# Held expert outputs, earlier likely tiles and new places around the last pair in a graph layer with routed experts

## The edit

The number of slots stays 109. The four extra slots for likely tiles (tiles that are probably, not surely, full) come with the list of the fifteenth pair instead of the last but one; a slot for which no tile is full runs on zero rows. Expert tiles are begun every 14 steps instead of every 16.5, so 84 are begun before the steps end, and all places of a tile's parts stand in a table. Three tiles (`BETWEEN`) have places of their own among the last pair's layers; the tiles behind them begin at step 36 of that pair. The last pair's layers have the pace of the others. The add of a tile comes 27 steps after its start instead of 23. The outputs of six tiles (6, 20, 34, 48, 62, 76) are not added but stored to memory; they are loaded into the gather buffers when the last edge step is through, and added during the last pair's layers. 103 slots instead of 102 run without a branch. In the second layer DVE's normalisation takes four operations of 128x256 with the scale and shift folded in, instead of two of 128x256 and two of 128x512, and DVE reads a window's columns into registers four steps earlier.

The diff, cut; left out are the semaphores, the waits by `added_before` in place of the slot number, and `at + pace * n` becoming `at + n` on every engine:

```diff
-LAST_MOE = 44
-MOE_EVERY = 16.5
+AMONG = 36
+MOE_EVERY = 14
 TAIL_EVERY = 6
-LAST_PACE = 0.8
 MAYBE = 4
+MAYBE_FROM = 14
+SPARE = 2
+HELD = 6
 SCATTERED = 2
+Spots = namedtuple("Spots", "turn scale up0 gelu0 up1 gelu1 down0 down1 out add")
+EVEN = Spots(0, 1, 3, 5, 5, 7, 8, 11, 13, 27)
+TAIL = Spots(0, 1, 3, 5, 4.5, 6.5, 11, 12.5, 14, 15)
+BETWEEN = (Spots(1, 1.5, 6, 8.5, 12.5, 13.5, 18.2, 18.4, 26.5, 27.5),
+           Spots(12.7, 14, 18.6, 20.5, 18.8, 22.5, 29.2, 29.4, 33, 34),
+           Spots(26.5, 27.5, 29.6, 31.5, 35.5, 36.2, 37, 38.5, 40.5, 41.5))
...
+        self.upto = [n + MAYBE if q >= MAYBE_FROM else n for q, n in enumerate(self.upto)]
         self.upto[-1] = self.upto[-2] + final
         self.NS = self.NQ - SCATTERED
         self.sorted_upto = [0] + [p[-1] + 1 for p in self.pairs[:self.NS]]
         self.SLOTS = self.upto[-1]
-        self.SURE = self.SLOTS - 3 - MAYBE
+        self.SURE = self.SLOTS - MAYBE - SPARE
         self.new = [b - a for a, b in zip([0] + self.upto, self.upto)]
-        self.pair_of, self.moe_beat, self.tail = [], [], []
+        self.pair_of, self.spots = [], []
+        last = self.beat[-1]
+        between = list(BETWEEN)
+        at = 0
         for q in range(self.NQ):
             for k in range(self.new[q]):
-                at = self.beat[q] + (LAST_MOE if q == self.NQ - 1 else FIRST_MOE if q < self.NS else LATE_MOE)
-                if self.moe_beat:
-                    at = max(at, self.moe_beat[-1] + (TAIL_EVERY if self.moe_beat[-1] >= self.ET else MOE_EVERY if k else 12))
+                at = max(at + MOE_EVERY, self.beat[q] + (FIRST_MOE if q < self.NS else LATE_MOE))
                 self.pair_of.append(q)
-                self.moe_beat.append(at)
-                self.tail.append(at >= self.ET)
+                if at < self.ET - 3 and between:
+                    self.spots.append(Spots(*(at + s for s in EVEN)))
+                elif between:
+                    self.spots.append(Spots(*(last + s for s in between.pop(0))))
+                    after = last + AMONG
+                else:
+                    self.spots.append(Spots(*(after + s for s in TAIL)))
+                    after += TAIL_EVERY
+        early = [j for j in range(self.SLOTS) if self.spots[j].add < self.ET]
+        self.held = [early[(2 * n + 1) * len(early) // (2 * HELD)] for n in range(HELD)]
+        self.held_beat = [last + 4 + 4 * n for n in range(HELD)]
...
+                if j in plan.held:
+                    yield plan.spots[j].out + 7
+                    k = plan.held.index(j)
+                    sp.wait_ge(s_yw, j + 1)
+                    sp.dma_start(kept[k * P:(k + 1) * P, :], y_sb[:, j % 2, :]).then_inc(s_kept, 16)
+            def bring_back(k):
+                yield ET + 0.5 + k
+                if k == 0:
+                    sp.wait_ge(s_partial, ET)
+                    sp.wait_ge(s_kept, 16 * HELD)
+                sp.dma_start(gathered[:, k, :], kept[k * P:(k + 1) * P, :]).then_inc(s_back[k], 16)
...
-                            yield at + (48 if q < NQ - 1 else 31) + 2 * i + c
+                            yield at + (48 if q < NQ - 1 else 36.5) + 2 * i + c
...
+            def others_done(j):
+                if j == 0:
+                    pool.wait_ge(s_pad, 16)
+                else:
+                    pool.wait_ge(s_added, 16 * plan.added_before(j))
+                if late:
+                    pool.wait_ge(s_late, 16 * late)
...
             def tile_out(j):
-                yield plan.moe_beat[j] + (15 if plan.tail[j] else 23)
-                add_outputs(j)
-            weave([pair(q) for q in range(NS, NQ)] + [tile_out(j) for j in range(plan.SURE)], step, ET)
+                nonlocal newest
+                yield plan.spots[j].add
+                if j not in plan.held:
+                    add_outputs(j)
+                newest = j + 1
+            def late_out(k):
+                nonlocal late
+                yield plan.held_beat[k]
+                pool.wait_ge(s_back[k], 16)
+                others_done(newest)
+                pool.indirect_dma_start(out, bass.IndirectOffsetOnAxis(ap=held_to[:, k:k + 1], axis=0), gathered[:, k, :], None,
+                                        compute_op=ALU.add).then_inc(s_late, 16)
+                late = k + 1
...
-                    yield edge_steps(i) + 1
+                    yield edge_steps(i) - 3
                     lo = dve.value_load(cols[0:1, i:i + 1], min_val=0, max_val=(AGG - 1) * D)
                     hi = dve.value_load(cols[0:1, W + i:W + i + 1], min_val=0, max_val=(AGG - 1) * D)
+                    yield edge_steps(i) + (1 if i < W - 1 else -0.5)
...
-                chain(normalise(sec, sec, 1))
-                chain(dve.tensor_tensor(per_pair(second[:, wide], m), per_pair(second[:, wide], m), over_tiles(g2_row, m), ALU.mult))
-                chain(dve.tensor_tensor(per_pair(second[:, wide], m), per_pair(second[:, wide], m), over_tiles(beta2_row, m), ALU.add))
-                yield at + pace * 22
+                yield at + 21
+                dve.wait_ge(s_var, 4 * q + 2)
+                for i in range(m):
+                    ins = dve.scalar_tensor_tensor(out=sec[i], in0=sec[i], scalar=n_moments[:, 2 * i:2 * i + 1], in1=g2_row, op0=ALU.subtract, op1=ALU.mult)
+                chain(ins)
+                dve.wait_ge(s_dev, 4 * q + 2)
+                chain(dve.reciprocal(n_rstd[:, 0:m], n_rstd[:, 0:m]))
+                for i in range(m):
+                    ins = dve.scalar_tensor_tensor(out=sec[i], in0=sec[i], scalar=n_rstd[:, i:i + 1], in1=beta2_row, op0=ALU.mult, op1=ALU.add)
+                chain(ins)
+                yield at + 22
...
+                yield at + 36.5 if q == NQ - 2 else at + 39
...
+                target = held_to[:, plan.held_before(j):plan.held_before(j) + 1] if j in plan.held else goes_to[:, one]
```

More of the change, by code:

```diff
@@ L1 @@
+from collections import namedtuple
 from contextlib import ExitStack
@@ L64, with held_before, added_before @@
 class Plan:
+    def held_before(self, j):
+        return sum(h < j for h in self.held)
+    def added_before(self, j):
+        return j - self.held_before(j)
     def __init__(self, nodes, edges, experts):
@@ L125, in gnn_moe @@
     stage = [nc.dram_tensor(f"sorted_rows{i}", (3 * P, ROW), F32, kind="Internal").ap() for i in range(2)]
+    kept = nc.dram_tensor("kept_outputs", (HELD * P, D), F32, kind="Internal").ap()
     queue = nc.dram_tensor("expert_queues", (E * CAP + P, ROW), F32, kind="Internal").ap()
@@ L152, in gnn_moe @@
         views = []
-        for width in (P, P, 2 * P, P, 1, 1, W, W, E, E, E * E, E, SLOTS - plan.upto[-2]):
+        for width in (P, P, 2 * P, P, 1, 1, W, W, E, E, E * E, E, max(plan.new)):
             views.append(const[:, at:at + width])
@@ L216, in gnn_moe @@
         pad = sb("pad", [P, ROW])
+        held_to = sb("held_to", [P, HELD], I32)
         x_in = sb("x_in", [P, X_RING, ROW])
@@ L260, in gnn_moe @@
             "slot_rows_turned", "slot_rows_scaled", "up_ready", "gelu_ready", "down_ready", "down_biased", "slot_output_weighted", "slot_output_added"))
+        s_kept, s_back, s_late = sem("output_kept"), [sem(f"kept_output_loaded{r}") for r in range(HELD)], sem("kept_output_added")
         block = ctx.enter_context(nc.Block())
@@ L325, in pair @@
                 if t + AGG < NT:
-                    yield at + pace * 3
+                    yield at + 3
                     n = min(m, NT - (t + AGG))
@@ L330, in pair @@
                     sp.dma_start(tiled(agg[:, s * D:(s + n) * D]), tile_rows(base, t + AGG, n)).then_inc(s_base[s // 2], 16)
-                yield at + pace * 25
+                yield at + 25
                 sp.wait_ge(s_x1, q + 1)
@@ L334, in pair @@
                 if q == 0:
-                    yield at + pace * 27
+                    yield at + 27
                     sp.wait_ge(s_ring, 1)
@@ L388, in tile_loads @@
             def tile_loads(j):
-                yield plan.moe_beat[j] - 14
+                at = plan.spots[j].turn
+                yield at - 14
                 if j == 0:
@@ L392, in tile_loads @@
                 load_weights(j)
-                yield plan.moe_beat[j] - 6
+                yield at - 6
                 load_rows(j)
-                yield plan.moe_beat[j] + 3
+                yield at + 3
                 load_bias(j)
-            weave([pair(q) for q in range(NQ)] + [tile_loads(j) for j in range(plan.SURE)], lambda n: None, ET)
+                if j in plan.held:
[9 more added lines that the diff above has]
+                sp.dma_start(gathered[:, k, :], kept[k * P:(k + 1) * P, :]).then_inc(s_back[k], 16)
+            weave([pair(q) for q in range(NQ)] + [tile_loads(j) for j in range(plan.SURE)] + [bring_back(k) for k in range(HELD)], lambda n: None, ET)
             for j in range(plan.SURE, SLOTS):
@@ L433, in pair @@
                 at, m = plan.beat[q], len(plan.pairs[q])
-                pace = LAST_PACE if q == NQ - 1 else 1
```

(91 more changed lines are left out.)

17 lines of the change are left out of this document (7 added, 10 removed).

## The program it belongs to

```python
# 6250 nodes of width 256, 206250 edges sorted by destination, 8 experts, top 2
v = layernorm(x)
agg = segment_sum(v[src] * edge_weight[:, None], dst, 6250)
h = agg + epsilon * v
h = relu(layer_norm(h @ w1.T + b1, g1, beta1))          # 256 -> 512
h = relu(layer_norm(h @ w2.T + b2, g2, beta2))          # 512 -> 256
x1 = x + h
xt = layernorm(x1)
probs = softmax(xt @ Wr + br)                           # 8 experts
top_p, top_idx = top_k(probs, 2)
weights = top_p / top_p.sum(-1)
xe = (layernorm(xt)) * ln_g[e] + ln_b[e]
y[e] = gelu(xe @ W1[e] + b1[e]) @ W2[e] + b2[e]         # 256 -> 1024 -> 256
out = x1 + (weights * y[top_idx]).sum(experts)
```

## The kernel as it stood

| | |
|---|---|
| median of 3 runs | 2512.64 us (2508.82 to 2519.21) |
| profiled execution, its own time | 2511.95 us |
| its span | 2510.1 us |
| PE busy | 2011.9 us (80%) |
| POOL busy | 1721.2 us (69%) |
| DVE busy | 1293.6 us (52%) |
| gathers L546, x1612 | 1548.2 us busy, 544.3 us idle before them, of that 509.0 "issue" |
| adds L571, x103 | 164.7 us busy, 212.9 us idle before them, of that 193.1 for `y_sb` of DVE |

### Its profile

How to read it: one execution, slowest core, us unless ns; L and a number is a source line. 1 busy time by engine, 2 the same in 40 slices (tenths; PEclk the granted TensorE clock), 3 DMA queues, 4 the chain that set the end, 5 groups by cost and what they waited for, 6 DMA issues and landing times.

```text
span 2510.1 us, 40921 instructions
## 1 busy us (share of the span) xinstructions
PE 2011.9 (80%) x9926; PEld 1610.5 (64%) x9926; DVE 1293.6 (52%) x4836; ACT 648.2 (26%) x1573; POOL 1721.2 (69%) x1728
## 2 busy tenths in 40 slices
PE   0677768788888878878888878888778888887896
PEld 0344436577676767767667767777667677766785
DVE  6355455466455556636556636636636645654211
ACT  4101002122223222313222322322312222223342
POOL 1777777777777777777777777777777777771211
PEclk9778879899899999989899989999989999998898
DMA  9954555666666666675666676666665666664563
GB/s 307 314 157 127 156 163 145 194 183 194 208 198 196 200 195 191 195 217 161 206 201 187 193 216 175 194 207 192 200 204 157 198 204 190 203 198 126 175 190 84
DMA packets 225484, 476.88 MB, mean 190 GB/s; under 512 B 42336, under 2 KB 140256, under 8 KB 219488
## 3 DMA queue, kind: packets, MB, share of 16 engines
q0 software_dynamic: 92592, 225.96, 33.6%
q1 hardware_dynamic: 131504, 247.16, 30.3%
q10 hardware_dynamic: 1152, 1.07, 0.1%
HBM read 426.62 MB, written 95.33 MB: 208 GB/s over the span
## 4 chain that ended last, share of the span: by engine, by line
PE 33%; SPq 22%; DMA 15%; issue 11%; POOL 9%; DVE 8%; ACT 1%; ACTq 1%; DVEq 0%; POOLq 0%
PE window L615 10%; POOL gathered L546 9%; PE up L712 9%; SPq L358 7%; DMA expert_queues<-sorted_rows 6%; PE down_bank L723 6%; SPq L356 5%; SPq L357 5%; DMA gathered<-normed_nodes,src_sb 4%; PE node L658 3%; DMA sorted_rows<-rows 3%; DMA x_in<-expert_queues 2%; PE node L692 2%; DVE select L852 1%; DVE n_stats L902 1%
## 5 line engine op out<-in xcount | busy, mean ns | idle before, releaser
L546 POOL DMA_INDIRECT gathered<-normed_nodes,src_sb x1612 | 1548.2, 960 | 544.3 <-issue 509.0
L615 PE MATMUL window<-gathered,select 128*128 128x256 f32 x3224 | 984.0, 425 | 304.3 <-DMA gathered<-normed_nodes,src_sb 274.8
L615 PEld LDWEIGHTS window<-gathered,select 128*128 128x128 f32 x3224 | 613.4, 209 | 554.1 <-issue 316.6
L852 DVE TENSOR_SCALAR select<-const,rel_sb,wgt_sb 128x128 f32<-128x128 f32 x1612 | 533.4, 366 | 831.5 <-PE window L615 799.0
L712 PEld LDWEIGHTS up<-xt,w_now 128*128 128x128 f32 x3296 | 412.1, 199 | 36.6 <-ACT xt L487 26.9
L712 PE MATMUL up<-xt,w_now 128*128 128x128 f32 x3296 | 416.9, 283 | 16.2 <-ACT xt L487 16.2
L723 PE MATMUL down_bank<-w_all,hid_t 128*128 x1648 | 421.2, 402 | 2.7 <-issue 1.5
L723 PEld LDWEIGHTS down_bank<-w_all,hid_t 128*128 128x128 f32 x1648 | 327.6, 202 | 60.3 <-issue 14.1
L498 ACT ACTIVATE hid_t<-up,small 128x128 f32<-128x128 f32 x824 | 235.5, 369 | 332.1 <-PE up L712 314.1
L571 POOL DMA_INDIRECT out<-y_sb,goes_to x103 | 164.7, 1599 | 212.9 <-DVE y_sb L1088 193.1
L487 ACT ACTIVATE xt<-xt_bank,small 128x128 f32<-128x128 f32 x206 | 83.2, 454 | 496.4 <-issue 438.7
(11 more groups left out here) (162 smaller groups left out, 1308.8 us busy)
## 6 DMA issues: line engine op xcount, KB each, us to landing
w_now<-expert_w SPq DMA_DIRECT2D x103, 1024.0 KB, 6.0
expert_queues<-sorted_rows SPq DMA_DIRECT2D x360, 130.0 KB
gathered<-normed_nodes,src_sb POOLq DMA_INDIRECT x1612, 3.1
x_in<-expert_queues SPq DMA_DIRECT2D x103, 130.0 KB, 4.3
bias<-expert_b SPq DMA_DIRECT2D x103, 128.0 KB, 5.7
sorted_rows<-rows SPq DMA_DIRECT2D x45, 260.0 KB, 3.2
w_all<-expert_w SPq DMA_DIRECT2D x8, 1024.0 KB, 17.6
w_all<-x SPq DMA_DIRECT2D x7, 896.0 KB, 11.7
```

The source lines that it names most:

```text
L546: pool.indirect_dma_start(gathered[:, n % RING, :], None, x_scratch, bass.IndirectOffsetOnAxis(ap=src_sb[:, n:n + 1], axis=0)).then_inc(s_ ...
L615: nc.tensor.matmul(window[i % 2][:, 0:D], select[:, n % SELS, :], gathered[:, n % RING, :], start=(n % WINDOW == 0), stop=(n + 1 == edge_s ...
L852: dve.tensor_scalar(select[:, n % SELS, :], iota, rel_sb[:, n:n + 1], wgt_sb[:, n:n + 1], ALU.is_equal, ALU.mult).then_inc(s_select, 1)
```

## Measured

New time over old: 1.0098, so slower.

The kernel after takes 2537.57 us (median of 7 runs, 2524.25 to 2542.65), against 2512.64 us before: a ratio of 1.0098 with an interval of [1.0074, 1.0122]. It is slower by about 1%.

The account below looks back on a forecast made before the run. GpSimd was taken to set the pace until the edges are through, then TensorE and the last pair's layers. Terms -4, -12, +6, -22, -8, -6 and +3 sum to -43 us: 2470 us, range 2448 to 2491 (8 in 10).

Parts of the forecast that it names:

- four more tiles crowding TensorE and the queues: While edges run: four more tiles crowd TensorE, the weight loads and the queues; allowed +6 us.
- GpSimd sets the pace while edges run: From 500 to 2260 us: GpSimd's gathers and adds fill the 1760 us, while TensorE waits 150.0 us for gathered rows.
- Six adds fewer: While edges run: 77 adds instead of 79 stand among GpSimd's gathers, -4 us.
- half of the adds' waits for their results: GpSimd while edges run: the adds' later place takes about half of their 23.2 us of waiting, -12 us.
- Three tiles fewer behind the last list: End of the kernel: 16 tiles instead of 19 left behind the last pair's list, 7.48 us each, -22 us.
- slot 102 without a branch: End of the kernel: slot 102 no longer behind a branch, where its up came after 13.5 us, not 7.48; -6 us.
- The last pair's layers: Last pair: TensorE shared with three tiles instead of four, shorter VectorE part, earlier register reads; -8 us.
- Empty slots: Likely tiles asked for at eleven lists instead of two may leave a slot empty, pushing one tile to the end; +3 us mean.
- The strongest way to no gain: Two or three empty slots, six adds delaying the last pair's scatter some 10 us, 10 us of slower gathers: about 2515 us.

## Review

### Why the prediction was wrong

The prediction was 2470 us, 43 us faster, with 10 of them from the edge steps and 36 from the end, less 3 for an empty slot. The kernel took 2537.57 us. The end came nearly as forecast (30.7 us less); the edge steps went the other way, by 57 us, and that decided it. Slower had been given a chance of 0.02.

**The cause.** The row loads of the expert tiles stood too late on SyncE for the places that the change gave to the tiles. SyncE issues every plain DMA in one order. The queue writes (16 DMAs per pair of node tiles, which put its sorted rows into the expert queues) keep it busy for some 39 us (714.39 to 753.10 us in one pair of the kernel before) and reach past the start of the next pair. With the likely tiles moved to an earlier list, the turn of an expert tile (the transposes of its rows) now fell right behind the start of a pair, where TensorE arrives before SyncE is through; with tiles 14 steps apart the first tile of a list mostly waited 8 to 11 us, where it had mostly waited 3 to 5. TensorE waited up to 14.01 us in order, the 16 gather buffers filled, and GpSimd stood still: from 500 to 2260 us it waited 89.7 us for TensorE, of which about 50 were real stops (an estimate, less 0.3 us for each of 131), against 25.3 us and none before. With nothing changed but the place of those loads (up to 30 steps ahead of the turn instead of 6) the kernel took 2492.96 us, 44.6 us less, and the last pair started 46.9 us earlier. With no outputs kept as well it took 2484.55 us, and the last pair started at 2279.2 us against 2277.7 before, with four more tiles done by then. In starts of the last pair: 46.9 us for the order, 8.8 for the kept outputs (2288.0 - 2279.2) and 1.5 for the rest make the 57.2 us.

The change's own parts, taken back one by one with the late loads left as they are, give the same sum another way: 35.9 us for the likely tiles' earlier place, with four tiles fewer then begun ahead of the last pair (2334.9 - 2299.0), 13.6 for the spacing (2299.0 - 2285.4), and 7.7 for all the rest, the kept outputs among it (2285.4 - 2277.7). Early row loads were not tried in the kernel before, so it is not shown how much of the 46.9 us that kernel could have won as well.

**The step that failed** is the term for four more tiles crowding TensorE and the queues, "+6 us". No row stood behind it; TensorE's 150.0 us of waits for gathered rows were read as GpSimd setting the pace, which leaves room on TensorE. But TensorE works in order, and its 76.4 us of waits for the tiles' rows, 20 of them, were in the same profile: it already met SyncE's queue writes about once in each pair. The page before also names SyncE (SPq) on the chain of work that ended last, well ahead of GpSimd (POOL), a hint though no proof:

```profile
PE 33%; SPq 22%; DMA 15%; issue 11%; POOL 9%; DVE 8%; ACT 1%; ACTq 1%; DVEq 0%; POOLq 0%
```

The price of a new place depends on what SyncE has issued by then, and the prediction never looked at SyncE's timeline. In place of +6, late row loads alone cost 46.9 us.

**GpSimd sets the pace while edges run.** That its gathers and adds, busy and idle time together, fill the 1760 us shows nothing: they also do so in the kernel after (1174.6 + 423.0 + 118.4 + 45.6, within 2 us). What shows it for the kernel before is that none of GpSimd's waits for TensorE was over 0.3 us, the gap ahead of any gather. It was no longer true of the kernel after: a pace-setter is one only as long as its buffers have room. The Trainium skill, page "Perfetto Trace Analysis", section "Optimization Strategy", says to look for the gaps between the slices of the contended engine and for what blocks it; the trace agrees, since the gap that TensorE ends on GpSimd grew from 25.3 to 89.7 us while a gather still took 0.96 us.

**Six adds fewer, -4 us, and half of the adds' waits for their results, -12 us.** Neither brought time. With all adds among the gathers the kernel took 2525.41 us, 12 us less than with six of them kept; with early row loads the difference was 8.4 us the same way. The time taken off GpSimd was spent waiting for TensorE. The adds' waits for their result `y_sb` were 28.2 us after, 23.2 before; with nothing kept they were 9.5, and 5.5 with early row loads besides, so the later place of the adds did halve them there. With outputs kept, VectorE, which writes `y_sb`, also waited longer for the tiles' biases, another load in SyncE's order: 68.1 us after, 44.5 before, 52.7 with nothing kept. Why a kept output costs is not settled. Four of the six stores stand at steps 60 to 64 of a pair, beside SyncE's queue writes, and one is seen among them at 1587.91 us, but SyncE waited only 3.0 us in all for the results to store, and a store moved elsewhere was not tried. Bringing the outputs back cost little, as forecast: from the last pair's first transpose to the end it is 201.7 us with them and 200.0 without.

**Three tiles fewer behind the last list and slot 102 without a branch, -28 us.** Right: from the first up behind that list to the end of the span it is 140.9 us (2536.6 - 2395.72) against 168.8 (2510.1 - 2341.29), -27.9. These are the rows after, on PE:

```profile
2334.88 1.12 PE L697 MATMUL node<-const,agg 128*128 128x128 f32 x4 [6.26 <-DVEq L951]
...
2395.72 6.42 PE L776 MATMUL up<-xt,w_now 128*128 128x128 f32 x32 [11.12 <-ACT xt L530]
...
2404.88 5.31 PE L776 MATMUL up<-xt,w_now 128*128 128x128 f32 x32 [2.52 <-ACT xt L530]
...
2503.52 3.84 PE L776 MATMUL up<-xt,w_now 128*128 128x128 f32 x32
...
2510.98 3.84 PE L776 MATMUL up<-xt,w_now 128*128 128x128 f32 x32
```

**The last pair's layers, -8 us.** Over-estimated: 60.8 us (2395.72 - 2334.88) instead of 63.6, so -2.8. The wait of 6.28 us that the earlier register reads should have shortened is still 6.26 us, and ScalarE, which ended an 8.51 us wait of the first tile behind the list, now ends one of 11.12 us.

**Empty slots, +3 us.** 103 tiles ran, as before; no slot more was needed.

**The strongest way to no gain** named two or three empty slots, late adds and 10 us of slower gathers. The first did not happen. The late adds held nothing: GpSimd's scatter of the last pair begins 45.4 us behind that pair's first transpose with them and 45.3 without. The time was lost while the edges ran, as the third says, but not by slower gathers: a gather took 0.96 us before and after, and GpSimd stood still between them.

### What to carry to other kernels

Before a piece of work is put at a new place on an engine that works in order, look up what the engine that feeds it will have issued by then; idle time of that engine's total says nothing about the place. When pieces move, move their loads too: data that is long in memory must not be asked for behind a chain of other writes. The Trainium skill, page "DMA: Bandwidth & Descriptors", section "Rules for kernel authors", says to issue a DMA early and wait for it late; the trace agrees, with 44.6 us of 2537.57 for loads issued up to 30 steps ahead instead of 6.

Taking work off the engine that sets the pace pays only while nothing else makes it stand still: here six adds fewer, with the stores and loads that this took, made the kernel slower by 8.4 to 12 us.

### What the runs showed that was not expected

Fewer tiles in the edge steps need not make these shorter. With tiles 16.5 steps apart throughout, four tiles take 66 steps and drift against a pair of 64; it took 2568.05 us, 30.5 more than at 14 steps. Of that, 25.9 us stand behind the last pair's first transpose, where four more tiles are left (227.6 - 201.7); the edge steps ended no earlier for having four tiles fewer. Another line of the plan, 12 steps instead of 16.5 for the first tile of a list (with the likely tiles late), gave 2515.81 us. Drifting turns met the bad places again and again: at steps 1.5 to 7.5 of a pair they waited 10.4 to 14.1 us, while at 14 steps the turns at steps 26, 40 and 54 of a pair had no wait of over 1 us for rows.

The sum of the waits for rows does not rank the kernels. Waits for rows of 215.9 us, 36 of them, went with 2515.81 us, and waits of 193.0 us, 22 of them, with 2537.57 us: short ones may be covered by the 16 gather buffers, which GpSimd fills in about 20 us (16 x 1.27). This was seen across kernels that differ in more than that, and was not isolated.

TensorE's granted clock was lower where it waited more. From 1500 to 2000 us it was 0.91 of full speed in the kernel after (19% idle), 0.93 in the kernel before (16% idle) and 0.94 with the rows early (13% idle). These are means over a stretch, between the two levels of 1.2 and 2.4 GHz. Whether a wait costs more than its own length by this was not measured.
